# Blanking only the ragged ends of a routed buffer, deeper row and weight buffering, and a moved ranking step in an attention, memory and expert layer

**Trace summary.** How to read it: one execution, slowest core, us unless ns; L and a number is a source line. 1 busy time by engine, 2 the same in 40 slices (tenths; PEclk the granted TensorE clock), 3 DMA queues, 4 the chain that set the end, 5 groups by cost and what they waited for, 6 DMA issues and landing times.

```text
span 1194.7 us, 20817 instructions
## 1 busy us (share of the span) xinstructions
PE 849.7 (71%) x5767; PEld 634.8 (53%) x5767; DVE 717.1 (60%) x2018; ACT 495.3 (41%) x1685; POOL 277.7 (23%) x310
## 2 busy tenths in 40 slices
PE   2398888888888888888818878688783456565562
PEld 1255555555555555555507758477583455555552
DVE  5468777877777777777747687786866111111113
ACT  2366655665666566656614433343321111111110
POOL 6121101110111011101145427273425011111111
PEclk9699999999999999999958978688796575655656
DMA  9992122211221122122100000000001433333334
GB/s 175 182 156 66 46 60 69 66 42 63 69 63 46 63 69 65 42 65 69 55 1 1 1 1 2 18 0 4 14 0 34 113 105 109 101 99 110 104 95 134
DMA packets 56827, 77.02 MB, mean 64 GB/s; under 512 B 5568, under 2 KB 40640, under 8 KB 56784
## 3 DMA queue, kind: packets, MB, share of 16 engines
q1 hardware_dynamic: 37680, 62.77, 18.5%
q10 hardware_dynamic: 16832, 9.06, 5.9%
q0 software_dynamic: 2272, 4.69, 1.1%
HBM read 62.25 MB, written 14.25 MB: 64 GB/s over the span
## 4 chain that ended last, share of the span: by engine, by line
PE 45%; DVE 29%; DMA 9%; issue 9%; POOL 5%; DVEq 2%; SPq 1%; ACT 0%; POOLq 0%
PE bank L539 10%; DMA xt<-routed 6%; DVE mx L983 6%; PE bank L644 5%; PE bank L735 5%; PE bank L746 5%; PE bank L553 5%; DVE nlold L1039 5%; PE bank L546 2%; DVE pT L1002 2%; PE bank L637 1%; PE bank L678 1%; PE bank L726 1%; POOL routed L450 1%; DMA cw<-in_ctxT 1%
## 5 line engine op out<-in xcount | busy, mean ns | idle before, releaser
L797 ACT ACTIVATE pr<-bank,mx 128x399 f32<-128x399 f32 (+1 forms) x518 | 217.4, 429 | 213.7 <-DVE mx L983 213.7
L539 PE MATMUL bank<-kTm,qbd 128*128 128x404 f32 x518 | 231.0, 541 | 0.3 <-ACT pr L797 0.3
L546 PEld LDWEIGHTS bank<-ident,pr 128*101 128x101 f32 x1024 | 137.0, 170 | 159.7 <-issue 103.3
L546 PE MATMUL bank<-ident,pr 128*101 128x128 f32 x1024 | 160.4, 280 | 83.1 <-DVE pT L1002 67.7
L983 DVE TENSOR_REDUCE mx<-bank 128x1 f32<-128x404 f32 x259 | 146.5, 573 | 105.1 <-PE bank L539 104.9
L430 POOL TENSOR_TENSOR qbd<-qT,head 128x1024 f32<-128x1024 f32 x34 | 64.6, 1902 | 478.1 <-PE bank L539 465.0
L1317 DVE TENSOR_SCALAR hV<-bank,b_s 128x128 f32<-128x128 f32 x78 | 23.9, 347 | 176.1 <-PE bank L735 175.9
L797 ACT ACTIVATION_READ_ACCUMULATOR pr<-bank,mx 128x1 f32 x518 | 105.9, 204 | 0.0
L539 PEld LDWEIGHTS bank<-kTm,qbd 128*128 128x128 f32 x518 | 85.4, 200 | 31.4 <-issue 19.2
L726 PE MATMUL bank<-ident,xt 128*128 128x128 f32 x39 | 16.7, 428 | 111.4 <-DMA xt<-routed 111.4
L1002 DVE COPY pT<-bank 101x512 f32<-101x512 f32 x128 | 87.6, 684 | 11.1 <-PE bank L546 11.0
(11 more groups left out here) (316 smaller groups left out, 1594.3 us busy)
## 6 DMA issues: line engine op xcount, KB each, us to landing
hk<-in_ctxT SPq DMA_DIRECT2D x34, 598.5 KB, 3.7
w_s<-in_W SPq DMA_DIRECT2D x78, 256.0 KB, 3.4
routed<-blank ACTq DMA_DIRECT2D x1, 8320.0 KB, 81.4
cw<-in_ctxT SPq DMA_DIRECT2D x34, 202.0 KB, 2.4
mk<-in_mask SPq DMA_DIRECT2D x34, 202.0 KB, 3.2
xt<-routed SPq DMA_DIRECT2D x39, 65.0 KB, 1.9
yp<-pairs SPq DMA_DIRECT2D x4, 512.0 KB, 4.4
out<-acc SPq DMA_DIRECT2D x4, 256.0 KB, 2.5
```

Of the source, the lines that this page charges most:

```text
L539: pe.matmul(EB[p][:, 0:W], qbd[s][:, 2 * p:2 * p + 2, :], kTm[s][:], start=True, stop=True).then_inc(s_E, 1)
L546: mm = pe.transpose(TB[p % 2][0:KS, r * P:r * P + P], pr[p % 4][:, r * KS:r * KS + KS], ident[:])
L797: ins = act.activation(pr[p % 4][:, lo:hi], EB[p][:, lo:hi], ACT.Exp, bias=mx[s][:, p:p + 1], accum_out=mx[s][:, k * PAIRS + p:k * PAIRS + ...
```

**Timings so far.**

| what | value |
|---|---|
| median of 3 runs (lowest to highest) | 1195.64 us (1195.11 to 1201.21) |
| the profiled execution: time, span | 1196.74 us, 1194.7 us |
| busy: TensorE, VectorE, ScalarE, GpSimd | 849.7, 717.1, 495.3, 277.7 us |
| shares of the chain that ended last | TensorE 45%, VectorE 29%, DMA 9%, issue 9%, GpSimd 5% |
| granted TensorE clock: 60 to 140 us / 880 to 900 us / 1000 to 1050 us | 0.98 / 1.00 / 0.60 |
| DMA busy share, rate: 0 to 60 us | 1.14, 178 GB/s |
| DMA busy share, rate: 1000 to 1050 us | 0.34, 102 GB/s |
| TensorE busy in 1000 to 1050 us | 29.98 us |
| `routed<-blank`, one DMA: size, issue to landing | 8320 KB, 81.4 us |
| `cw<-in_ctxT`, 34 DMAs: median issue to landing | 2.4 us |
| `w_s<-in_W`, 78 DMAs; `xt<-routed`, 39 DMAs: median | 3.4 us; 1.9 us |
| DVE L1141 `tixf` and L1146 `onehot` on the chain, third group | 2.48 us, 3.01 us |

**Computes.**

```python
x = x + xattn(ctx, ctx, layernorm(x), mask)      # 16 heads of 8, 1601 keys, masked energies become 1e-20
x = x + delta_memory(layernorm(x))               # 4 heads of 32, one chunk of 64: triangular system, state starts at 0
x = x + ffn(layernorm(x))

def ffn(x, Wg, W1, b1, W2, b2):                  # 8 experts, 128 -> 512 -> 128, top 2
    xs = x.reshape(-1, 128)                      # 2048 tokens
    weights, sel = top_k(xs @ Wg, 2)
    weights = softmax(weights, axis=1)
    h = relu(einsum('td,edf->etf', xs, W1) + b1[:, None, :])
    out_e = einsum('etf,efd->etd', h, W2) + b2[:, None, :]
    picked = out_e[sel, tok[:, None]]
    return einsum('tk,tkd->td', weights, picked)
```

**Patch.**

- Each expert's region gets 128 rows more (`SLOTS`), a row gets two more columns, and one blank tile lies behind the last region. The fill at the start writes only that tile. After the last scatter GpSimd reads where each expert's rows end (`end_t`) and writes 128 blank rows there, eight DMAs. Tiles without work read the blank tile.
- Spare output rows differ between the three `ys` buffers (`SLOT_COL`).
- Six buffers of rows and four of each weight matrix; SyncE issues the rows of tile j ahead of the weights of tile j-2.
- `rank` and `place` move to the first of the four steps of the triangular system; TensorE waits for `rank_read`, since both use PSUM bank 1.
- `select` works on four tiles with one instruction where it had four (eight for `onehot`), `max` and `max_index` apart.

```diff
-SLOTS = TOK
-ROW = D + 2
+SLOTS = TOK + P
+NX, NW = 6, 4
+ROW = D + 4
+SLOT_COL = (D, D + 2, D + 3)
...
-        routed = nc.dram_tensor("routed", (E * SLOTS, ROW), F32, kind="Internal").ap()
-        pairs = nc.dram_tensor("pairs", (2 * TOK + 2, D), F32, kind="Internal").ap()
+        routed = nc.dram_tensor("routed", (E * SLOTS + P, ROW), F32, kind="Internal").ap()
+        pairs = nc.dram_tensor("pairs", (2 * TOK + 6, D), F32, kind="Internal").ap()
...
+            xt = [sb(f"xt{s}", [P, ROW], stack=st3) for s in range(NX)]
+            w1_s = [sb(f"w1_s{s}", [P, F], stack=st3) for s in range(NW)]
+            w2_s = [sb(f"w2_s{s}", [P, F], stack=st3) for s in range(NW)]
             xT = [sb(f"xT{s}", [P, P], stack=st3) for s in range(2)]
             hA = [sb(f"hA{s}", [P, 2, P], stack=st3) for s in range(2)]
             hV = [sb(f"hV{s}", [P, 2, P], stack=st3) for s in range(2)]
...
@@ -316,22 +320,27 @@
             sp.wait_ge(s_x, 16)
 
             sp.wait_ge(s_tiles, 1)
-            sp.wait_ge(s_routed, 16 * 2 * TILES)
+            sp.wait_ge(s_routed, 16 * (2 * TILES + E))
             sp.wait_ge(g["tile_done"], 1)
-            for j in range(NT):
+            def rows(j):
+                r = sp.value_load(row_t[0:1, j:j + 1], min_val=0, max_val=E * SLOTS)
+                if j >= NX:
+                    sp.wait_ge(s_ys, j - NX + 1)
+                sp.dma_start(xt[j % NX][:], routed[bass.ds(r, P), :]).then_inc(s_xt[j % NX], 16)
+
+            def weights(j):
                 e = sp.value_load(expert_t[0:1, j:j + 1], min_val=0, max_val=E - 1)
-                r = sp.value_load(row_t[0:1, j:j + 1], min_val=0, max_val=(E - 1) * SLOTS + (SLOTS - P))
-                s = j % 3
-                if j >= 3:
-                    sp.wait_ge(s_xTp, j - 2)
-                    sp.wait_ge(s_ys, j - 2)
-                sp.dma_start(xt[s][:], routed[bass.ds(r, P), :]).then_inc(s_xt[s], 16)
-                if j >= 3:
-                    sp.wait_ge(s_hp, j - 2)
-                sp.dma_start(w1_s[s][:], W1[:, bass.ds(e, 1), :].rearrange("p a f -> p (a f)")).then_inc(s_w1[s], 16)
-                if j >= 3:
-                    sp.wait_ge(s_yp, j - 2)
-                sp.dma_start(w2_s[s][:], W2[:, bass.ds(e, 1), :, :].rearrange("p a c d -> p (a c d)")).then_inc(s_w2[s], 16)
+                if j >= NW:
+                    sp.wait_ge(s_hp, j - NW + 1)
+                sp.dma_start(w1_s[j % NW][:], W1[:, bass.ds(e, 1), :].rearrange("p a f -> p (a f)")).then_inc(s_w1[j % NW], 16)
+                if j >= NW:
+                    sp.wait_ge(s_yp, j - NW + 1)
+                sp.dma_start(w2_s[j % NW][:], W2[:, bass.ds(e, 1), :, :].rearrange("p a c d -> p (a c d)")).then_inc(s_w2[j % NW], 16)
+            for j in range(NT + 2):
+                if j < NT:
+                    rows(j)
+                if j >= 2:
+                    weights(j - 2)
             for s in range(3):
                 sp.wait_ge(s_sent[s], 16 * ((NT - s + 2) // 3))
...
-            pool.memset(blank[:, D:D + 1], float(2 * TOK)).then_inc(s_blank, 1)
+            for s in range(3):
+                pool.memset(blank[:, SLOT_COL[s]:SLOT_COL[s] + 1], float(2 * TOK + 2 * s)).then_inc(s_blank, 1)
...
@@ -470,8 +480,6 @@
                     c.link(pool.tensor_tensor(fb[u][:], fe[u][:, 1:2].to_broadcast(KQS),
                                               nlskip[:, bt(u), :].rearrange("p b k -> p k b").unsqueeze(3).to_broadcast(KQS), ALU.mult))
                     pool.tensor_tensor(fa[u][:], fa[u][:], fb[u][:], ALU.add).then_inc(g["f_sums"], 1)
-                if gi == 1:
-                    pool.wait_ge(s_fill, 16)
                 if gi >= 2:
                     scatter(gi - 2)
                 for u in range(LANES):
@@ -488,6 +496,11 @@
                 assert c.n == POOL_GROUP, c.n
             scatter(GROUPS - 2)
             scatter(GROUPS - 1)
+            pool.wait_ge(s_count, 1)
+            pool.wait_ge(s_fill, 16)
+            for e in range(E):
+                r = pool.value_load(end_t[0:1, e:e + 1], min_val=0, max_val=E * SLOTS - P)
+                pool.dma_start(routed[bass.ds(r, P), :], blank[:]).then_inc(s_routed, 16)
             for j in range(NT):
                 pool.wait_ge(s_ys, j + 1)
                 pool.indirect_dma_start(pairs, bass.IndirectOffsetOnAxis(ap=dest[j % 3][:], axis=0), ys[j % 3][:], None)\
...
@@ -689,8 +702,12 @@
                         else:
                             pe.wait_ge(g["yT_ready"], 3 * LANES * gi + LANES * (k - 1) + u + 1)
                         pe.transpose(bank[2 * u][:, 0:P], (yT if k else u0T)[u][:], ident[:]).then_inc(g["yT_psum"], 1)
+                    if k == 0 and routing:
+                        rank(gi - 1)
                     for u in range(LANES):
                         pe.wait_ge(g["y_ready"], 4 * LANES * gi + LANES * k + u + 1)
+                        if k == 0 and u == 0 and routing:
+                            pe.wait_ge(g["rank_read"], gi)
                         if k < 3:
                             apply(bank[2 * u + 1], yy[u], eT[u]).then_inc(g["ey_psum"], 1)
                         else:
@@ -699,8 +716,6 @@
                 for u in range(LANES):
                     pe.wait_ge(g["oW_ready"], at(u))
                     pe.matmul(bank[2 * u][:, 0:P], oW[u][:], wr[:], start=True, stop=True).then_inc(g["mem_psum"], 1)
-                if routing:
-                    rank(gi - 1)
                 for u in range(LANES):
                     pe.wait_ge(g["normed2"], at(u))
                     pe.transpose(bank[2 * u + 1][:, 0:P], xn[u][:], ident[:]).then_inc(g["n2T_psum"], 1)
...
             def turn_x(j):
-                pe.wait_ge(s_xt[j % 3], 16 * (j // 3) + 16)
+                pe.wait_ge(s_xt[j % NX], 16 * (j // NX) + 16)
                 if j >= 2:
...
             for dst, src in ((wg, Wg), (b1_s, b1), (b2_s[:].rearrange("p e d -> p (e d)"),
                                               b2.rearrange("e d -> (e d)").partition_broadcast(P))):
                 act.dma_start(dst if dst is not wg and dst is not b1_s else dst[:], src).then_inc(s_ffn, 16)
-            act.wait_ge(s_blank, 1)
+            act.wait_ge(s_blank, 3)
             act.wait_ge(s_pool, NPOOL["blank"])
-            act.dma_start(routed.rearrange("(p r) c -> p r c", p=P), blank[:].unsqueeze(1).to_broadcast([P, E * SLOTS // P, ROW])).then_inc(s_fill, 16)
...
@@ -1133,25 +1149,24 @@
 
                 dve.wait_ge(g["logits_read"], LANES * k + LANES)
                 carry(v)
-                each(v, lambda u: dve.max(top[u][:], lg[u][:]))
+                each(v, lambda u: dve.max(top[:, u, :], lg[:, u, :]))
                 carry(v)
-                each(v, lambda u: dve.max_index(tix[u][:], top[u][:], lg[u][:]))
-                for u in range(LANES):
-                    v.step(dve.tensor_tensor(ldiff[:, bass.ds(LANES * k + u, 1)], top[u][:, 1:2], top[u][:, 0:1], ALU.subtract))
-                each(v, lambda u: dve.tensor_copy(tixf[u][:], tix[u][:, 0:2]))
-                for u in range(LANES):
-                    v.step(dve.tensor_copy(xs[:, bass.ds(LANES * k + u, 1), D + 1:D + 2].rearrange("p a c -> p (a c)"), tixf[u][:, 0:1]))
-                for rank in range(2):
-                    for u in range(LANES):
-                        v.step(dve.tensor_scalar(onehot[:, rank, u, :], expert_i[:], tixf[u][:, rank:rank + 1], None, ALU.is_equal))
-                v.wait()
+                each(v, lambda u: dve.max_index(tix[:, u, :], top[:, u, :], lg[:, u, :]))
+                v.step(dve.tensor_tensor(ldiff[:, bass.ds(LANES * k, LANES)], top[:, :, 1], top[:, :, 0], ALU.subtract))
+                v.link(dve.tensor_copy(tixf[:], tix[:, :, 0:2].rearrange("p j r -> p r j")))
+                v.step(dve.tensor_copy(xs[:, bass.ds(LANES * k, LANES), D + 1:D + 2].rearrange("p a c -> p (a c)"), tixf[:, 0, :]))
+                v.link(dve.tensor_tensor(onehot[:], expert_i[:].unsqueeze(1).unsqueeze(1).to_broadcast([P, 2, LANES, E]),
+                                         tixf[:].unsqueeze(3).to_broadcast([P, 2, LANES, E]), ALU.is_equal))
                 dve.tensor_tensor(hits[:], onehot[:, 0], onehot[:, 1], ALU.add).then_inc(g["hits_ready"], 1)
 
             def place(k, v):
 
                 dve.wait_ge(g["rank_psum"], k + 1)
                 v.step(dve.tensor_reduce(ghits[:], hits[:].rearrange("p j e -> p e j"), AX.X, ALU.add))
-                v.link(dve.tensor_tensor(place_s[:].rearrange("p j e -> p (j e)"), bank[1][:, 0:LANES * E], ebase[:], ALU.add))
+                dve.tensor_tensor(place_s[:].rearrange("p j e -> p (j e)"), bank[1][:, 0:LANES * E], ebase[:], ALU.add)\
+                   .then_inc(g["rank_read"], 1)
+                v.wait()
+                dve.wait_ge(g["rank_read"], k + 1)
                 v.step(dve.tensor_tensor(seen[:], seen[:], ghits[:], ALU.add))
```

(67 more changed lines are left out.)

**Effect.** The edit saved 12.4% of the run time.

| what | before | after |
|---|---|---|
| median beside each other on the same chip | 1197.21 us | 1048.05 us (1047.34 to 1053.19, 4 runs) |
| ratio of the runs, 95% interval | | 0.876, 0.8722 to 0.8798 |
| span of the profiled execution | 1194.7 us | 1045.7 us |
| mean granted clock | 0.837 | 0.912 |

The changed kernel is faster by 149 us. The forecast was 1069 us, 1045 to 1115.

What follows compares the result with a forecast made beforehand. The prediction took a closed circle of waits in the expert loop to bound the kernel. Its terms summed as 1195.6 - 124 (loop) - 10 (start) - 7 (selection and ranking) + 14 (blank writes) = 1069 us, range 1045 to 1115.

Steps and rivals of the forecast that it cites:

- The slowest of SyncE, TensorE and the DMA engines: Expert loop after the change: SyncE 2.65 us, TensorE about 2.3 (4.1 at lower clock), DMA engines 2.2 us a tile.
- The circle: Expert loop: row load waits for an earlier tile's result, TensorE for the rows, 6.59 us a round; more buffers open it.
- the forecast's floor: Expert loop: SyncE's unhindered 2.65 us to issue a tile, with 2.9 us a tile taken for the sum.
- The clock: Expert loop: a busy TensorE gets full clock, about 2.3 us a tile; if it stays low, 4.1 us, about 1115 us.
- The loop's term: Expert loop: 2.9 us a tile plus 6 us pipe fill, 119 us in place of 243 us, so -124 us.
- The blank writes: Way into the expert loop: eight register loads and blank writes behind the last scatter cost about +14 us.
- The start: First window's load: 14.51 us beside the big fill, where the median is 2.4 us, so about -10 us.
- The memory stage: Merged selection gives some 4 us in each of three groups, ranking costs some 2 us back: -7 us with last selection.
- All four terms: Whole kernel: expert loop -124 us, first window's load -10, selection and ranking -7, blank writes +14 us.
- The slow case: Loads and scatters queue, round stays 6.6 us, blank writes and ranking cost 20 us over the start's gain: about 1206 us; slower 0.02.

**Why the forecast was right on the whole, and where its steps were off.**

**Main cause, shown.** The loads of the expert loop were freed from a circle. With three row buffers the load of a tile's rows waited for the result of three tiles back, while TensorE's order of work put the transpose of those rows ahead of the projections that give the next result. A round of the kernel before was the landing (1.7 to 1.9 us), then two projections (3.65 us) and the hand-over, 6.59 us in the round read for the forecast and 6.19 us on average. The changed kernel with only these loads put back, three buffers each and one tile issued at a time, took 1179.0 us in its one run, so they are worth 131 of the 149 us; first load to last scatter went from 244.9 to 113.2 us.

**Which part of the loop's change did it.** The kernel before with six row buffers and nothing else took 1092.2 us, its round 3.31 us. What was left was a second circle, from rows through both projections to the weight buffer that they free and back to the rows issued behind it, 6.26 us over two rounds. A fourth weight buffer with the old order of issue gave 2.79 us (1054.6 us for the kernel), and issuing rows two tiles ahead as well 2.74 us (1048.1 us). The forecast took buffers and order as one thing; nearly all of it is buffers.

**"The slowest of SyncE, TensorE and the DMA engines" was right, and it is SyncE.** The forecast read 2.65 us a tile from the first unhindered issues of the kernel before. In the changed kernel most rounds are 2.65 us, and some wait, 2.74 us on average. With half of the weight bytes the DMA engines were busy to 0.51 in place of 0.80, but the loop was slower, 3.05 us a round and 1061.7 us, since each issue of weights took SyncE 0.15 to 0.17 us longer. With the load of W2 issued by ScalarE, the same bytes ran at 0.85 DMA share and free rounds took 2.18 us. The average was 2.53 us; the medians, 1043.6 beside 1048.1 us, have overlapping intervals of their ratios, and the profiled spans are 6.4 us apart. The Trainium skill, page "DMA: Bandwidth & Descriptors", section "Issuing engines are not separate DMA queues", says that issuing from several engines saves only the time on the sequencer, "which is usually small relative to the DMA itself". The first half agrees with this run; here the second does not, as a tile's issues and register loads, 2.65 us, outlast the 2.2 us that the DMA engines were busy for a tile (0.80 x 2.74).

**The circle was not gone, only just shorter than SyncE's cycle; the forecast did not look for it, and that was luck.** It took the circle to be open once the rows are in early. With W2 issued by ScalarE the chain of waits shows one that is left: W1 lands, the two projections give a result, the result frees a row buffer, rows are issued and then the next W1. It took 7.62 us over three rounds, 2.54 us a round, so it held that run. By the same reading it lies only 0.11 us a round under SyncE's 2.65 us in the changed kernel (an estimate, since it was read in the other run). With three weight buffers in place of four the circle that was left took 3.31 us a round, and the forecast's floor would have been wrong.

**The clock was right.** The forecast allowed for 4.1 us of TensorE work a tile at the lower level and about 2.3 us at full clock, and took the latter. The granted clock was 0.60 while TensorE stood still in every round, and 1.00 from 930 us on in the changed kernel. With the old loads put back into the changed kernel it was 0.66, and with six row buffers as the only change to the kernel before it rose from 0.64 to 0.97 in 950 to 1000 us. So the low clock was a result of the circle, and it lengthened it: the two projections on the chain took 3.65 us in the kernel before and 1.92 us in the run with six row buffers.

**The loop's term was 8 us too small.** It was put at 124 us (from 243 us to 39 rounds of 2.9 us and 6 us to fill the pipe) and measured 131.7 us (from 244.9 to 113.2 us). Of the margin of 0.25 us a round over SyncE's own 2.65 us, waits used 0.09 us: 39 x 2.74 + 6 is the 113 us measured. The forecast also read its 243 us as 39 rounds of 6.59 us, which would be 257 us; the stage's own length was used in the sum, so this did no harm.

**The blank writes were the term that missed: 14 us forecast, 3.75 us measured.** The step was "about 1.0 us to make a GpSimd DMA and as much around it", which for eight would even be 16 us. About 1.0 us is what an indirect scatter took (0.96 us); a plain write took 0.54 us (eight in 4.33 us). The forecast also set the register loads behind the scatters. They were not there: the queue made all eight from 894.9 to 903.4 us, while the scatters ran until 903.8 us. The way from the last scatter to the first row load is 7.54 us, and was 3.79 us (3.20 us in the changed kernel without the eight writes). With the large fill restored and the eight writes left out the kernel took 1055.4 us, 7.3 us more, where a cost of 14 us would have made it faster.

**The start was right.** Forecast 10 us, measured 11.2 us at the beginning of the memory stage. The first window's load, issued at the same 36 us, was followed by its first matmul at 50.53 us beside the 8320 KB fill and at 38.55 us without it. Putting the fill back brought 49.17 us.

**The memory stage was undersized: 7 us forecast, 10.8 us measured** (9.1 in the groups, 1.7 in the last selection). The direction of both halves was right. The ranking inside the first triangular step does cost time: from the start of the transposes to the first apply 0.75 us before, 2.31 us after in the last group. The two parts were not run apart, so their sizes stay open. That the scatters of the third group can now start at 875.81 us brought nothing: the last eight start when the last row numbers are there (915.7 us before, 893.7 us after), and before, the earlier eight had ended by just that time.

**All four terms erred to the same side.** Loop, blank writes, memory stage and start were off by 8, 10, 4 and 1 us, 23 us in all, and the forecast lay 21 us too high; none of the errors cancelled another. The slow case does not add up as written: blank writes and ranking costing 20 us more than the start gives would be 1195.6 + 20 = 1216 us, not 1206 us.

**What to carry to other kernels.**

When a reload waits for a result, write down the whole circle, through every engine's order of work, and divide its length by the number of rounds that the buffers let it span; if that is more than any engine's own work, another small buffer is worth more than any faster instruction, and the next circle must be looked for at once. Here a round took 6.19 us with three row and three weight buffers, 3.31 us with six and three, 2.79 us with six and four, and 2.74 us with rows issued two tiles ahead. The next floor can be read from the old trace, as the spacing at which the issuing engine works while its waits are all met: here SyncE's 2.65 us. A large fill at the start is not free even if its own landing is waited for only long afterwards.

**What the runs showed of the hardware that was not expected.**

- The issue of a DMA took SyncE longer with 64 partitions (0.48 and 0.54 us) than with 128 (0.33 and 0.37 us), rows of 2 KB in both.
- GpSimd's queue did its register loads for the eight blank writes (894.9 to 903.4 us) while the last eight scatters (894.01 to 903.8 us) still ran ahead of those writes.
- VectorE's small copies and two-input operations in the merged selection took five to eight times as long in the third group, where GpSimd multiplies at the same time, as behind the last. `MAX8` and the index search took 0.16 us in both. Timelines of after, third group (two VectorE lines, one of GpSimd) and then the selection behind the last group:

```profile
852.12 1.20 DVE L1157 COPY xs<-tixf 128x4 f32<-128x4 f32 x1
853.23 1.36 DVE L1158 TENSOR_TENSOR onehot<-expert_i,tixf 128x64 f32<-128x64 f32 x1
```

```profile
852.00 4.95 POOL L494 TENSOR_TENSOR inT<-inT,up 128x512 f32<-128x512 f32 x4
```

```profile
889.65 0.17 DVE L1157 COPY xs<-tixf 128x4 f32<-128x4 f32 x1
889.73 0.22 DVE L1158 TENSOR_TENSOR onehot<-expert_i,tixf 128x64 f32<-128x64 f32 x1
```

1.20 and 1.36 us are about the 1.24 us of one GpSimd multiply (4.95 us for four). The Trainium skill, page "SBUF — State Buffer", section "Who interferes with whom", has a copy in its two-port mode, and a two-input operation on SBUF, wait for a GpSimd instruction that holds the shared ports, each for a whole instruction. The trace agrees in size, 1.20 and 1.36 us for work of 0.17 and 0.22 us; no run here took GpSimd's work away. That fewer and wider instructions helped the selection by fewer such waits is likely, but was not tested.
